# Splitting the first score products of a second self-attention and spreading them over the end of a token stage

## The edit

`score` can now do one of the two accumulation steps of a piece (`part`), and `turn` can do the first four or the remaining transposes alone (`piece`). In the list after the last turn, the second piece of score 0 is cut in two and moved to either side of `turn_x2` of tile 15; `feed_forward` of tile 14 comes after `turn_hidden` of tile 15; `feed_forward` of 15 comes before `turn_x3` of 14; score 1 is split around `values` of 14; the first four transposes of attention tile 0 come before `values` of 15; score 2 and the first piece of score 3 come before their old places, with the rest of turn 0 between them. The number of products is the same.

```diff
-    def score(self, pe, n, piece=None):
+    def score(self, pe, n, piece=None, part=None):
...
             for m in range(DC):
+                if part is not None and m != part:
+                    continue
                 mm = pe.matmul(self.ps_s[:, n % 2, lo:hi], self.q_t[:, b, m, i * P:width], self.keep.x3t[:, m, b * S + lo:b * S + hi],
                                start=m == 0, stop=m == DC - 1)
-            if hi == width:
+            if hi == width and part != 0:
                 mm.then_inc(self.scores, 1)
...
-    def turn(self, pe, n):
+    def turn(self, pe, n, piece=None):
...
         for k in range(i + 1):
+            if piece is not None and k // 4 != piece:
+                continue
             mm = pe.transpose(self.ps_t[:, k * P:(k + 1) * P], self.pr[:, n % 2, k * P:(k + 1) * P], self.keep.ident[:])
-        mm.then_inc(self.turned, 1)
+        if piece != 0:
+            mm.then_inc(self.turned, 1)
...
             nxt.score(pe, 0, 0)
+            nxt.score(pe, 0, 1, 0)
             last(turn_x2, 15)
+            nxt.score(pe, 0, 1, 1)
             last(turn_x3, 13)
             last(hidden, 15)
             last(values, 13)
-            nxt.score(pe, 0, 1)
             last(turn_hidden, 14)
             pe.wait_ge(gelu, NT)
             nxt.project(pe, 2)
-            last(feed_forward, 14)
             pe.wait_ge(hqt_out, NT - 1)
             last(turn_hidden, 15)
+            last(feed_forward, 14)
             nxt.project(pe, 3)
+            last(feed_forward, 15)
             last(turn_x3, 14)
-            last(feed_forward, 15)
+            nxt.score(pe, 1, 0)
             last(values, 14)
-            nxt.score(pe, 1)
+            nxt.score(pe, 1, 1)
             last(turn_x3, 15)
+            pe.wait_ge(res3, NT)
+            nxt.turn(pe, 0, 0)
             last(values, 15)
-            pe.wait_ge(res3, NT)
+            nxt.score(pe, 2)
             pe.wait_ge(vw_out, NT)
             pe.wait_ge(hqt_out, NT)
-            for n in range(NT - 4):
+            nxt.turn(pe, 0, 1)
+            nxt.score(pe, 3, 0)
+            nxt.turn(pe, 1)
+            nxt.weigh(pe, 0)
+            nxt.score(pe, 3, 1)
+            nxt.turn(pe, 2)
+            nxt.weigh(pe, 1)
+            for n in range(3, NT - 4):
                 nxt.tensor(pe, n)
```

## What the kernel has to compute

```python
h = gelu(quant_act(x2) @ quant_weight(w1).T)          # layer 0, 1024 hidden features
x3 = layernorm(x2 + quant_act(h) @ quant_weight(w2).T)
q = (x3 @ Wq + bq) / sqrt(256)                         # layer 1, one head of 256
k = x3 @ Wk + bk
v = x3 @ Wv + bv
scores = where(causal, einsum("bid,bjd->bij", q, k), -inf)
ctx = einsum("bij,bjd->bid", softmax(scores), v)
x4 = layernorm(x3 + ctx @ Wo + bo)
```

## Where the time went without the edit

| what | before |
|---|---|
| time, median of 3 runs (lowest, highest) | 951.76 us (951.2, 952.57) |
| profiled execution: its time, its span | 952.36 us, 950.6 us |
| PE busy, share of the span | 936.5 us, 99% |
| VectorE (DVE) busy, share | 597.2 us, 63% |
| ScalarE (ACT) busy, share | 531.9 us, 56% |
| granted TensorE clock, all 40 slices of the span | 9 tenths or more |
| PE idle before `turn_x2` of tile 15 / `turn_x3` of 13 | 0.61 us / 0.55 us |
| PE idle before `turn_x3` of tile 14 | 0.38 us |
| PE idle before `values` of 15 / first `turn` of the attention | 0.46 us / 0.51 us |
| `turn_hidden` of tile 14 starts on PE | at 742.21 us |
| `turn_hidden` of tile 15 starts on PE | at 745.30 us |
| x3 of tile 14 normalised by DVE, from its residual's start | 745.50 us to 748.01 us |
| second `turn` of the attention starts on PE | at 759.05 us |

### Its profile

How to read it: one execution, slowest core, us unless ns; L and a number is a source line. 1 busy time by engine, 2 the same in 40 slices (tenths; PEclk the granted TensorE clock), 3 DMA queues, 4 the chain that set the end, 5 groups by cost and what they waited for, 6 DMA issues and landing times.

```text
span 950.6 us, 17210 instructions
## 1 busy us (share of the span) xinstructions
PE 936.5 (99%) x6355; PEld 598.3 (63%) x6370; DVE 597.2 (63%) x1715; ACT 531.9 (56%) x1337; POOL 213.2 (22%) x376
## 2 busy tenths in 40 slices
PE   9999999999999999999999999999999899999997
PEld 4544455545444444556777777777776576878885
DVE  2566555576555556556348888888887534566766
ACT  3565665665566566555446666766665432345552
POOL 0130000000000000021224343343433211146665
PEclk9999999999999999999999999999999999999999
DMA  8410101001013100002401102110001321011100
GB/s 307 162 40 23 40 23 35 12 23 40 23 40 89 40 23 23 24 1 79 136 1 56 56 1 78 57 47 32 1 20 48 90 82 44 28 41 34 45 23 34
DMA packets 26039, 47.66 MB, mean 50 GB/s; under 512 B 2381, under 2 KB 16868, under 8 KB 25060
## 3 DMA queue, kind: packets, MB, share of 16 engines
q1 hardware_dynamic: 25956, 46.56, 14.9%
HBM read 31.87 MB, written 14.68 MB: 49 GB/s over the span
## 4 chain that ended last, share of the span: by engine, by line
PE 94%; DVE 3%; POOL 1%; ACT 1%; issue 1%; POOLq 0%
PE a_ps_s L664 17%; PE a_ps_o L734 14%; PE a_ps_s L715 13%; PE t_ps_c L1455 7%; PE t_ps_w L1435 6%; PE t_ps_a L247 5%; PE t_ps_s L2047 4%; PE t_ps_o L2066 3%; PE a_ps_o L1023 3%; PE a_ps_s L1001 3%; PE t_ps_w L1443 2%; PE t_ps_f L2085 2%; PE t_ps_x L1514 1%; PE t_ps_c L1496 1%; PE t_ps_h L1478 1%; PE t_ps_s L2055 1%
## 5 line engine op out<-in xcount | busy, mean ns | idle before, releaser
L806 ACT ACTIVATE a_probs<-a_probs,a_negmax 128x1024 f32<-128x1024 f32 (+7 forms) x256 | 195.0, 763 | 126.3 <-DVE a_negmax L859 126.3
L859 DVE CUSTOM_DVE_ANT_0 a_probs<-a_ps_s,a_hide 128x1024 f32<-128x1024 f32 (+4 forms) x160 | 126.5, 821 | 92.4 <-PE a_ps_s L715 92.4
L734 PE MATMUL a_ps_o<-a_probs,a_v_s 128*64 128x512 f32 (+3 forms) x768 | 134.4, 492 | 0.0
L715 PE MATMUL a_ps_s<-a_q_t,a_k_t 64*64 64x512 f32 (+7 forms) x1536 | 128.1, 471 | 0.0
L664 PE MATMUL a_ps_s<-a_xt,a_w 128*64 128x512 f32 (+1 forms) x520 | 115.6, 586 | 0.0
L715 PEld LDWEIGHTS a_ps_s<-a_q_t,a_k_t 64*64 64x64 f32 x1536 | 65.2, 133 | 60.9 <-issue 54.2
L734 PEld LDWEIGHTS a_ps_o<-a_probs,a_v_s 128*64 128x64 f32 x768 | 49.8, 136 | 78.0 <-issue 71.4
L664 PEld LDWEIGHTS a_ps_s<-a_xt,a_w 128*64 128x64 f32 x520 | 36.6, 137 | 64.4 <-issue 59.6
L1435 PE MATMUL t_ps_w<-k_wk,t_nt 128*128 128x390 f32 (+1 forms) x192 | 70.5, 517 | 0.1
L1602 ACT ACTIVATE t_pr<-t_ps_w,t_mx 128x78 f32<-128x78 f32 x256 | 60.1, 335 | 15.5 <-DVE t_mx L1719 15.2
L1455 PE MATMUL t_ps_c<-k_vw,t_pt 128*128 128x256 f32 x300 | 67.3, 379 | 0.0
(11 more groups left out here) (223 smaller groups left out, 1564.3 us busy)
## 6 DMA issues: line engine op xcount, KB each, us to landing
d_heads<-a_out SPq DMA_DIRECT2D x16, 512.0 KB, 2.8
t_heads<-d_heads SPq DMA_DIRECT2D x8, 1024.0 KB, 5.4
a_w<-in_a_w SPq DMA_DIRECT2D x7, 384.0 KB, 4.0
x_wkv<-in_w_t SPq DMA_DIRECT2D x2, 1024.0 KB, 10.9
t_xb<-in_x SPq DMA_DIRECT2D x8, 256.0 KB, 5.6
d_x<-t_x SPq DMA_DIRECT2D x4, 512.0 KB, 6.7
a_xb<-d_x SPq DMA_DIRECT2D x2, 1024.0 KB, 8.6
d_x<-a_x SPq DMA_DIRECT2D x16, 128.0 KB, 1.7
```

Source lines behind the costliest of these rows:

```text
L715: mm = pe.matmul(ps_s[c * DH:(c + 1) * DH, h, at:at + hi - lo], k_t[rows, m % 2, keys:keys + DH], q_t[rows, m % 2, lo:hi], start=True, sto ...
L734: mm = pe.matmul(ps_o[rows, lo:hi], v_s[:, i % 2, k, rows], probs[:, i % 2, h, at:at + hi - lo], start=j == 0, stop=last)
L806: nc.scalar.activation(probs[:, i % 2, h, lo:lo + n], probs[:, i % 2, h, lo:lo + n], ACT.Exp, bias=negmax[:, m % 2, j, h:h + 1], scale=-1. ...
L859: nc.vector.tensor_tensor_reduce(to, held, hidden, -1.0, 3.4e38, ALU.add, ALU.min, negmax[:, m % 2, j, h:h + 1]).then_inc(maxed, 1)
```

## Expected

The prediction took PE to bound the kernel: 1.72 us of score 3 moved ahead, less 0.25 us for a later second `turn`, gains about 1.5 us, so 951.76 - 1.5 = 950.3 us, range 949.2 to 951.7.

## Measured

New time over old: 0.9985, so close to no change.

Over 22 runs each, the changed kernel takes 950.8 us (median; 949.99 to 951.64) and the kernel before 952.02 us (951.2 to 952.94). The ratio of the times is 0.9985, with a 95% interval of 0.9979 to 0.9992: about 1.4 us, 0.15%, faster; the medians differ by 1.22 us. (The 951.76 us given at the start was the median of three runs.)

The account below looks back on a forecast made before the run.

Parts of the forecast that it names:

- PE bounds the passage and what follows: Whole kernel: PE is busy 99% of the span, so only its idle time in the passage can be won.
- The first two gaps: Before `turn_x2` of 15 and `turn_x3` of 13: 0.61 and 0.55 us filled, new waits of 0.35 and 1.2 us.
- The first piece, said to fit: First gap: half a score piece, 0.86 us, fits; the second half runs over, making `hidden` of 15 0.25 us later.
- feed_forward of 14, now behind turn_hidden of 15: Before `turn_hidden` of 15: wait of 1.2 us, since `feed_forward` of 14 (0.89 us), which filled it, now stands behind.
- Score 1 around values, half a turning before values of 15 and score 2 early: End of the passage: these moves close the gap of 0.51 us and most of that of 0.46.
- The sum: At the second `turn`: starts about 759.3 instead of 759.05 us, with 1.72 us of score 3 done; gain about 1.5 us.
- The strongest way to a slower kernel: Before turns 1 and 2: turn 0 ends about 1 us later, PE waits, about 953 us; chance of slower 0.07.
- Five gaps, 2.5 us of idle time and some 3.6 us with their tails: PE in the passage: gaps of 0.61, 0.55, 0.38, 0.46, 0.51 us, each with a tail of about 0.2 us.

## Afterwards

### Why the prediction was right, and which size was off

**The cause.** The kernel is faster because PE stands still for 1.1 us less behind the last `turn_x3` (0.31 us lost where it was 1.44): half of the first turning and score 2 now stand where it waited for copies of ScalarE. Take as the passage the time from the start of `project(pe, 1)` to the start of the second `weigh` of the attention: 33.67 us before, 32.35 after. With only the part of the list behind the last `turn_x3` changed, it fell by 1.12 us of these 1.32, and the kernel took 950.67 us against 952.17 (ratio 0.9988, 0.9979 to 0.9997); with only the part up to the last `turn_x3` changed it fell by 0.17 us, and the kernel took 951.76 us (ratio 0.9997, 0.9988 to 1.0006). No run takes the moves of the late part apart. The piece of score 3 wins nothing by its move: the time from the second `turn` to the second `weigh` fell by 1.73 us, its own 1.72.

**PE bounds the passage and what follows, so only idle time can be won.** Right. From the second weighing to the end of the span it is 184.5 us before and after, so 1.30 us won in the passage are 1.3 us of the span.

**The first two gaps, before `turn_x2` of 15 and `turn_x3` of 13, are filled but given back as waits.** Right, and shown. Gaps of 0.61 and 0.55 us went, waits of 0.31 and 1.09 us came at the turnings of the hidden tiles. Forecast were 0.35 and 1.2, but with the tail of the product before counted in; so counted they measured 0.49 (740.75 to 741.24 us) and 1.3 us (743.4 to 744.70). The reason is the chain of waits: `hidden` of tile 15, its GELU and VectorE's rounding end in `turn_hidden` of 15, and the second score piece, which ran over, started `hidden` 0.26 us later (739.03 against 738.77 us), as forecast (0.25). The first piece, said to fit, ran over too, by 0.09 us (`turn_x2` at 737.79 against 737.70). With the score piece put back in one behind `values` of 13, 1.16 us of idle time returned and the passage still took 0.21 us less than the changed kernel's. That the early part wins 0.17 us all the same goes with the third gap, 0.38 us before `turn_x3` of 14, which `feed_forward` of 15 now fills: 1.54 us of brackets became 1.40, with one stop fewer. No run undoes that edit alone.

**feed_forward of 14, now behind turn_hidden of 15, leaves a wait open that it used to fill.** Right. With it put back ahead, the wait fell from 1.09 to 0.19 us and the passage took 0.60 us less than the changed kernel's (950.41 us in the times, whose interval, 0.9971 to 0.9989 of before, overlaps the changed kernel's, and it was timed in another series, so the trace carries this point).

**Score 1 around values, half a turning before values of 15 and score 2 early close the last gaps.** Right for the half turning and score 2: the 0.46 and 0.51 us are gone, and 1.44 us lost in that stretch became 0.31. Of the 0.31, 0.19 us still stand before `values` of 15, which waits for ScalarE's copy of x3 until 753.72 us. Splitting score 1 had no part in it: with score 1 whole and only the list behind the last `turn_x3` changed, it is 11.87 us from that `turn_x3` to the second `weigh`, against 11.86 in the changed kernel.

**The sum: one piece of score 3 ahead (1.72 us) less a second turning 0.25 us late, 1.5 us in all.** The form is right, and the mis-sized term is the 0.25: the second `turn` came at 759.48 instead of 759.05 us, 0.43 us late. 1.72 - 0.43 = 1.29 us, and the trace has 1.30. The missing 0.18 us arose at two hand-overs from VectorE to PE that the working put at nothing: `turn_hidden` of 15 started at 744.70 with its input ready at 744.55 (forecast 744.56), and `turn_x3` of 14 at 748.78 with its input ready at 748.73. So `turn_x3` of 14 stood at 748.78 instead of 748.6, and all behind it kept that distance.

**The strongest way to a slower kernel,** late masking and copies starving turns 1 and 2, did not happen. The first turning did end 1.3 us later, but masking of tile 2 came 1.2 us earlier (758.07 against 759.25 us), because it had stood behind score 2, which now comes sooner. The copy of the first probabilities came 1.3 us later and ended at 758.97 us, still 0.5 us ahead of the second `turn` that needs it. The second and third `turn` show no idle time.

**Five gaps, 2.5 us of idle time and some 3.6 us with their tails, as what could be won at most.** With tails of 0.2 us the sum is 2.51 + 1.0 = 3.5 us; the forecast did not rest on it. The list invites a wrong reading: a gap's length says nothing of its worth. The two longest of the five, filled with these pieces, cost 0.21 us.

The Trainium skill, Perfetto Trace Analysis, section Optimization Strategy, advises finding the gaps on the engine in question and the semaphore that ends each, and making that dependency start sooner or end faster. These runs bear that out in its second half: work in a gap ahead of `hidden` of 15 left its dependency where it was and pushed the next one 0.26 us later.

### What to carry to other kernels

On an engine that is nearly full, follow the chain before filling a gap: work that comes ahead of a product which starts a long trip over other engines must fit into the gap, while work between that product and the one that needs its result is free. When the same pieces can go to either place, put them inside the round trip. And measure such small changes start to start between two products that all versions share; here that repeated within 0.02 us and resolved 0.2 us where the whole times, with 11 runs of each variant, left some 0.9 us of uncertainty either way.

### What the runs showed of the hardware

- Between the end of the input and the start on PE, 0.15 to 0.16 us passed at the bf16 transposes of the hidden tiles (741.08 to 741.24, 744.55 to 744.70 us in the changed kernel), but only 0.05 us at the f32 transposes of x3 of tile 14 (748.73 to 748.78 us). The type does not divide them: in the kernel before, f32 transposes (`turn_x3` of 13) started at 738.52 us, 0.15 us behind the copy of ScalarE that they waited for (738.37), and `values` of 15 at 753.93 us, 0.05 us behind its own (753.88). In these five, the delay is short where the wait that ended last is the first that the program writes for the product, and long where it is the second. No run tests this.
- The profile names the GELU of tile 15 as what ended the wait of `turn_hidden` of 14. The program has no such wait there; it needs the GELU of tile 14, long done, and the quantised tile of 14, which VectorE had finished at 741.08 us. The weight load of `turn_hidden` started at 741.20 us, ahead of the end of that GELU at 741.21 us. Likewise the first `turn` before, put down to "issue", stood behind ScalarE's copy of the last `values`, which ended at 755.47 us, 0.10 us ahead of it.
- The kernels are the same up to the second projection, yet in the six traces it starts between 731.43 and 732.44 us. One execution differs from the next by up to 1 us before the changed code is reached, as much as the change is worth.
